# Attention probabilities turned by DMA instead of by TensorE, both halves of the values on 128 rows

## The chip, the cores and the metric

One core of one Trainium2 chip. The metric is the device time of one execution in microseconds (us); three executions of the kernel before took 1297.9 to 1298.84 us.

## The reference

128 graphs of 64 nodes with 384 features and an adjacency matrix each. A graph attention layer with 12 heads of 32 features, then two rounds of a second layer whose weights depend on the side of the diagonal, with residuals around both:

```python
h = relu(layernorm(x))
q, k, v = heads(h @ Wq + bq), heads(h @ Wk + bk), heads(h @ Wv + bv)
scores = where(adj > 0, q @ k.T / sqrt(32) + beta * adj, -9e15)
x = x + softmax(scores) @ v
h = relu(layernorm(x))
for r in range(2):
    delta = softmax(h @ h.T / sqrt(384)) * adj
    attn = delta / (sum(delta) + 1e-10)
    hl, hs, hr = h @ Wl[r].T + bl[r], h @ Ws[r].T + bs[r], h @ Wr[r].T + br[r]
    ctx = (attn * upper) @ hl + diag(attn) * hs + (attn * lower) @ hr
    h = relu(layernorm(ctx, eps=1e-12) * g[r] + b[r])
x = x + h
```

## The kernel before

The work is cut into 32 units of 4 graphs: 256 nodes, two tiles (t = 0, 1) of 128 nodes, two graphs of 64 nodes in each tile. Every matrix product is done in float16 halves: an operand is split into a high half (rounded) and a low half (what is left), and three products (low with high, high with low, high with high) are added up in PSUM.

Three stages are in flight in one pass i of the loop: the attention layer of unit i (suffix 0), the first round of unit i-1 (E) and the second round of unit i-2 (F); the output's norm of unit i-3 is done in the same pass. Each engine has its own program with a `body(i)` in which the steps stand in an order written out by hand, and semaphores join them. 36 passes run (i from -1 to 34), and 30 of them (i from 2 to 31) have all three stages.

TensorE's order in a pass, with the names used below: QK (projections of queries and keys, 54 matmuls), TE (transposes of `z1`), V (values, two tiles), TF (transposes of `c_E`), DE tile 0 (`weigh_sides` for its two graphs, `weigh_self`), S (`scores`), U (`similarity`), DF tile 0 (sides, self), DF tile 1 sides, P (`flip_probabilities`, 12 transposes of the exponentials), DF tile 1 self, DE tile 1 sides, A (`flip_attention`), DE tile 1 self, O (`attend`), CF and CE (`context`). `FILLS` and `BANKS` give each product its PSUM bank, and `wait_bank` waits for the last reader of the bank's former content.

Two shapes of stationary operand occur. The products over a full 128 columns (QK, V, self, S, P, A, O, transposes) use the whole array. The products of one graph (sides, U, C) have 64 stationary columns and go in pairs, one to rows 0 to 63 of the output, one to rows 64 to 127. Below these are called wide and narrow.

The probabilities before: `subtract_max` (GpSimd) takes the maximum off the scores `s`, `exp_scores` (ScalarE) takes the exponential in place, TensorE turns it into bank P, ScalarE copies the high half to `px_hi` in 8 pieces of 64 partitions (line 731) and VectorE the low half to `px_lo` (line 1089). `px` is block-diagonal over the two graphs, its other blocks zero from the start, so one matmul of 128 contracted rows serves both graphs.

The SyncE program issues all DMAs, in its own hand-written order, each wait holding up what stands behind it: the queries' move `qx_both` (4 DMAs), the store of the output, `x_old` from `x_mid`, the DMA transpose of `h_nat` into `hT_A` for the next unit, the next `x_ln`, `x_mid` from `x_res`, the next `x_res`, `adjs`, `adj0`. Unit i+1's input norm (`norm_stats("0")`, `inverse_root("0")`, `norm_split`, the low half of `h_nat` on GpSimd) is done in pass i.

Of the kernel before, what the change touches and what calls it, by code (L numbers as in the profile page):

```python
# [30 lines left out]
P = 128  # L31
N = 64
# [25 lines left out]
def wround(r, which):  # L58
# [15 lines left out]
BANKS = {  # L74
    "QK": (0, 1, 2), "TE": (3, 4), "V": (5, 6), "TF": (7, 0), "DE": (1, 2, 3, 3, 7, 0), "S": (4, 5, 6, 7), "U": (0,),
    "DF": (1, 2, 3, 4, 5, 6), "P": (7, 0, 1, 2), "A": (1,), "O": (2, 4), "CF": (5, 6), "CE": (7, 3),
}
PER = {}
for _fill in FILLS:
    PER[_fill[0]] = PER.get(_fill[0], 0) + 1  # L80

LAG = {"QK": 0, "V": 0, "S": 0, "P": 0, "O": 0,
# [10 lines left out]
    "qx_moved": 16 * HC, "x1_aged": 16, "x1_moved": 16, "stored": 16, "hA_turned": 16,  # L93
# [3 lines left out]
    "attn": 1, "a_hi": 1, "exp0": 2, "p_hi": 8,  # L97

    "q_lo": 6, "tE_lo": 2, "v_lo": 2, "a_lo": 1, "d_fullE": 4, "d_fullF": 4, "hsE": 2, "hsF": 2,
    "u_max": 1, "u_nmax": 1, "side_sums": 1, "easum": 1, "den": 1, "rden": 1, "diag": 1,  # L100
    "s_t": 1, "madd": 1, "s_sum": 4, "s_max": 2, "p_lo": 8, "osum": 2, "o_ready": 2,
# [5 lines left out]
    "d_loE": 4, "d_loF": 4, "tF_lo": 3, "hA_lo": 2, "am": 1, "ea": 1,  # L107
    "shift0": 1, "shift1": 1, "shiftE": 1, "rstd0": 1, "rstd1": 1, "rstdE": 1, "rstdF": 1,
    "xb": 1, "s_sub": 2, "x1": 2,
# [3 lines left out]
def build(nc, x, adj, weights, cols, rows, biases, beta, out):  # L113
    U = x.shape[0] // UG
    ctx = ExitStack()
    with ctx:
# [31 lines left out]
        v_half = [sb(f"v_{n}", [P, T, H, VC], F16) for n in ("hi", "lo")]  # L148
# [3 lines left out]
        px = [sb(f"px_{n}", [P, T, H, G, N], F16) for n in ("hi", "lo")]  # L152
        o_rsum = sb("o_rsum", [P, T, H])
        o = hT_full[:, :, :].rearrange("p c n -> p (c n)").rearrange("p (t d) -> p t d", t=T)
        x1_mid = sb("x1_mid", [P, T, D])
        x1_old = sb("x1_old", [P, T, D])

# [8 lines left out]
        am = sb("am", [P, 2 * T, 3, N])  # L166
        ea = sb("ea", [P, 2 * T, 3, N])
        side_sum = sb("side_sum", [P, 2 * T, 3])
# [19 lines left out]
        def chunks_of(*bufs):  # L188
            return [b[:, k * D:(k + 1) * D] for b in bufs for k in range(b.shape[1] // D)]
        early = chunks_of(px[0][:, :, :, :, :].rearrange("p t h g q -> p (t h g q)").bitcast(F32)[:, 0:C * D],  # L190
                          px[1][:, :, :, :, :].rearrange("p t h g q -> p (t h g q)").bitcast(F32)[:, 0:C * D],
                          qx[0].rearrange("p a b c -> p (a b c)").bitcast(F32)[:, 0:C * D])
        late = chunks_of(*(b[:, :, :].rearrange("p t d -> p (t d)") for b in (c_s["E"], c_s["F"], x1_old, x1_mid, z1)))
# [57 lines left out]
        def last_read(g, k):  # L251

            return {
                "QK": ("q_lo", 2 * k + 2), "V": ("v_lo", k + 1), "S": ("s_sum", k + 1),
                "P": ("p_lo", 2 * k + 2), "O": ("o_ready", k + 1), "TF": ("tF_hi", 2 + k),
                "TE": ("tE_lo", k + 1),
                "U": ("u_exp", 1), "A": ("a_lo", 1),
                "D" + g[1:]: (("hs" + g[1:], k // 3 + 1) if k % 3 == 2
                              else ("d_full" + g[1:], 2 * (k // 3) + k % 3 + 1)),
                "C" + g[1:]: ("c_ready" + g[1:], k + 1),  # L260
            }[g]
# [3 lines left out]
        SPECIAL_FIRST = range(-1, 3)  # L265
        LOOP = (3, U - 2)
# [12 lines left out]
        def _(sp):  # L279
            def x_rows(u):  # L280
                return x.rearrange("b n d -> (b n) d")[bass.ds(u * UN, UN), :].rearrange("(t p) d -> p t d", p=P)

# [26 lines left out]
            def body(i):  # L309
                if live(i):  # L310
# [15 lines left out]
                u = i - 1  # L326
                if live(u - 2):
                    sp.wait_ge(sem["out_ready"], due("out_ready", u - 2))
                    sp.dma_start(out.rearrange("b n d -> (b n) d")[bass.ds((u - 2) * UN, UN), :]
                                 .rearrange("(t p) d -> p t d", p=P), c_s["F"][:, :, :]).then_inc(sem["stored"], 16)  # L330

                if live(u - 1):
                    sp.wait_ge(sem["x1_aged"], due("x1_aged", u - 1))
                    sp.dma_start(x1_old[:, :, :], x1_mid[:, :, :]).then_inc(sem["x1_moved"], 16)
# [9 lines left out]
                if live(i + 2):  # L344
                    sp.dma_start(x_ln[:, :, :], x_rows(i + 2)).then_inc(sem["x_in"], 16)
                if live(u):
                    if live(u - 1):
                        sp.wait_ge(sem["x1_moved"], due("x1_moved", u - 1))
                    sp.wait_ge(sem["x1"], due("x1", u))
                    sp.dma_start(x1_mid[:, :, :], x_res[:, :, :]).then_inc(sem["x1_aged"], 16)  # L350
                if live(u + 1) and live(u):
                    sp.wait_ge(sem["x1_aged"], due("x1_aged", u))
                    sp.wait_ge(sem["z1"], due("z1", u))
                    sp.dma_start(x_res[:, :, :], x_rows(u + 1)).then_inc(sem["xres_in"], 16)
                if joint_live(i):
                    if joint_live(i - 1):
                        sp.wait_ge(sem["am"], due("am", i - 1))
                    tiles = joint_tiles(i)
                    sp.dma_start(adjs[:, joint_span(i), :],
# [788 lines left out]
```

## Time and profile before

| | |
|---|---|
| median of 3 executions | 1298.79 us |
| the profiled execution, its own time | 1297.73 us |
| its span, first to last instruction | 1296.0 us |
| mean granted TensorE clock | 0.979 of full |
| PE (TensorE matmuls) busy | 1219.9 us, 94% |
| DVE (VectorE) busy | 1055.7 us, 81% |
| POOL (GpSimd) busy | 927.4 us, 72% |
| ACT (ScalarE) busy | 810.7 us, 63% |
| DMA queue 1 | 103.19 MB, 29.6% of 16 engines |

Times are from the span's start. PE is matmuls, PEld weight loads. The chain of waits is followed back from the last instruction to whatever released each step; a view of it in a window lists its pieces in order. SPq is SyncE's issue of DMAs.

### The profile page before, as it was taken

To read this page: it belongs to the slowest core of one execution; us is meant where nothing else is said; L and a number is where in the kernel's file an instruction comes from. 1 tells how busy PE (TensorE), PEld (TensorE's weight loads), DVE (VectorE), ACT (ScalarE), POOL (GpSimd) and SP (SyncE) were. 2 spreads that over 40 slices of the span, in tenths; PEclk is the share of its full clock that TensorE was granted. 3 is DMA by queue.
4 is the path that set the end of the run, shared out by engine and by line. 5 is a ranking of instruction groups with operands and counts; after the bars stand their busy time and mean duration, and the time that the engine had idled before them with its cause. 6 is when DMAs were issued, how large, how long until landed. Compare 5 with 4: busy or idle time off the path is not lost.

```text
span 1296.0 us, 45200 instructions
## 1 busy us (share of the span) xinstructions
PE 1219.9 (94%) x16640; PEld 896.7 (69%) x16640; DVE 1055.7 (81%) x2372; ACT 810.7 (63%) x1854; POOL 927.4 (72%) x1145
## 2 busy tenths in 40 slices
PE   2489999999999999999999999999999999999884
PEld 1357777777777777777777777777777777777652
DVE  3567898888889888888888888889888888988854
ACT  4446666666766666676666667666666766666542
POOL 3356877777787777777777777787777778777654
PEclk9689999999999999999999999999999999999987
DMA  7323222323322232332223233322323332223110
GB/s 205 98 70 83 75 58 68 93 81 93 93 73 65 60 93 81 93 93 77 66 59 89 81 93 93 88 59 65 79 83 91 93 92 66 64 69 80 58 40 37
DMA packets 225142, 103.71 MB, mean 80 GB/s; under 512 B 188240, under 2 KB 216784, under 8 KB 225104
## 3 DMA queue, kind: packets, MB, share of 16 engines
q1 hardware_dynamic: 225104, 103.19, 29.6%
q8 instruction: 25, 0.41, 0.1%
q14 instruction: 13, 0.11, 0.0%
HBM read 40.25 MB, written 12.58 MB: 41 GB/s over the span
## 4 chain that ended last, share of the span: by engine, by line
PE 91%; DVE 2%; POOL 2%; SPq 2%; ACT 2%; DMA 1%; issue 1%; POOLq 0%; DVEq 0%; ACTq 0%
PE bank L424 29%; PE bank L396 21%; PE bank L386 15%; PE bank L458 5%; PE bank L477 5%; PE bank L499 4%; PE bank L488 3%; PE bank L378 3%; PE bank L411 3%; PE bank L443 1%; SPq L290 1%; DVE px_lo L1089 1%; DMA hT_A<-h_nat 1%; POOL s L834 0%; DMA z<-weights 0%
## 5 line engine op out<-in xcount | busy, mean ns | idle before, releaser
L424 PE MATMUL bank<-w_hi,hT_E 128*64 128x384 f16 x1536 | 201.7, 331 | 0.0
L424 PE MATMUL bank<-w_hi,hT_F 128*64 128x384 f16 x1536 | 200.0, 329 | 0.0
L386 PE MATMUL bank<-hT_A,w_hi 128*128 128x256 f16 x1152 | 193.3, 275 | 0.0
L386 PE MATMUL bank<-hT_A,w_lo 128*128 128x256 f16 x576 | 158.8, 276 | 24.5 <-DMA hT_A<-h_nat 24.5
L1089 DVE TENSOR_TENSOR px_lo<-bank,px_hi 64x384 f16<-64x384 f32 x256 | 142.2, 555 | 16.0 <-ACT px_hi L731 9.0
L991 DVE TENSOR_TENSOR d_full<-bank,bias_rows 128x384 f32<-128x384 f32 x256 | 133.6, 551 | 24.8 <-PE bank L424 19.1
L731 ACT CAST px_hi<-bank 64x384 f16<-64x384 f32 x256 | 121.2, 474 | 42.5 <-PE bank L488 37.0
L827 POOL TENSOR_TENSOR d_half_F<-d_full,d_half_F 128x384 f16<-128x384 f32 x128 | 115.0, 919 | 43.4 <-ACT d_half_F L620 43.4
L671 ACT ACTIVATE q_both<-bank,param_cols 128x256 f16<-128x256 f32 x96 | 41.4, 465 | 156.5 <-PE bank L386 156.5
L882 POOL TENSOR_TENSOR x_res<-x_res,param_rows 128x768 f32<-128x768 f32 x32 | 58.1, 1816 | 107.1 <-DMA x_res<-x 107.1
L424 PE MATMUL bank<-w_lo,hT_E 128*64 128x384 f16 x768 | 127.6, 329 | 0.0
L424 PE MATMUL bank<-w_lo,hT_F 128*64 128x384 f16 x768 | 127.2, 328 | 0.0
L424 PEld LDWEIGHTS bank<-w_hi,hT_E 128*64 128x64 f16 x1536 | 87.6, 111 | 51.7 <-issue 15.9
L386 PEld LDWEIGHTS bank<-hT_A,w_hi 128*128 128x128 f16 x1152 | 113.7, 99 | 13.7
L424 PEld LDWEIGHTS bank<-w_hi,hT_F 128*64 128x64 f16 x1536 | 87.7, 111 | 45.1 <-issue 10.1
L827 POOL TENSOR_TENSOR d_half_E<-d_full,d_half_E 128x384 f16<-128x384 f32 x128 | 114.6, 916 | 4.9 <-ACT d_half_E L620 4.8
L786 POOL TENSOR_SCALAR ve<-mv 128x2 f32<-128x2 f32 x64 | 20.4, 319 | 118.1 <-DVE mv L926 118.1
L396 PE MATMUL bank<-w_hi,hT_F 128*128 128x384 f16 x384 | 104.4, 327 | 0.0
L396 PE MATMUL bank<-w_hi,hT_E 128*128 128x384 f16 x384 | 104.4, 327 | 0.0
L663 ACT ACTIVATE s<-s 128x768 f32<-128x768 f32 x64 | 54.0, 844 | 74.1 <-POOL s L834 74.1
L396 PE MATMUL bank<-w_hi,hT_A 128*128 128x384 f16 x384 | 98.8, 326 | 0.0
L834 POOL TENSOR_TENSOR s<-s,s_max 128x768 f32<-128x768 f32 x64 | 93.1, 1475 | 3.2 <-DVE s_max L1014 3.2
(138 smaller groups left out, 3644.8 us busy)
## 6 DMA issues: line engine op xcount, KB each, us to landing
x_ln<-x SPq DMA_DIRECT2D x32, 384.0 KB, 3.8
x_res<-x SPq DMA_DIRECT2D x32, 384.0 KB, 3.2
qx_both<-q_both SPq DMA_DIRECT2D x128, 96.0 KB, 2.3
x_mid<-x_res SPq DMA_DIRECT2D x32, 384.0 KB, 4.2
x_old<-x_mid SPq DMA_DIRECT2D x32, 384.0 KB, 2.9
out<-c_F SPq DMA_DIRECT2D x32, 384.0 KB, 2.5
adj<-adj SPq DMA_DIRECT2D x64, 64.0 KB, 2.8
adjs<-adj SPq DMA_DIRECT2D x31, 128.0 KB, 3.1
```

Source lines behind the costliest of these rows:

```text
L386: last = nc.tensor.matmul(out_ap, wh[:, w, c, m * P:(m + 1) * P], h_[:, c, hh, node0:node0 + nodes], start=(n == 0), stop=(n == 3 * C - 1))
L396: last = nc.tensor.matmul(out_ap, h_[:, c, hh, t * P:(t + 1) * P], wh[:, w, c, :], start=(n == 0), stop=(n == 3 * C - 1))
L424: last = nc.tensor.matmul(out[side * N:(side + 1) * N, 0:D], h_[:, c, hh, at], wh[:, wround(r, which), c, :], start=(n == 0), stop=(n == 3 ...
L458: last = nc.tensor.matmul(ps(g, t)[own, 0:D], aT[:, ah, slot + t, own], d_half[stage_][:, t, gr, dh, :], start=(n == 0), stop=(n == 2))
L477: last = nc.tensor.matmul(dst, qx[qh][:, c * UG + graph, slot:slot + 2, :].rearrange("p h q -> p (h q)"), k_half[kh][:, c, graph * N:(grap ...
L663: nc.scalar.activation(s[:, t, :, :], s[:, t, :, :], ACT.Exp).then_inc(sem["exp0"], 1)
L731: nc.scalar.copy(px[0][own, t, 2 * BP * b:2 * BP * (b + 1), g, :], ps("P", n)[own, 0:BP * P].rearrange("p (h q) -> p h q", q=N))\
L827: nc.gpsimd.tensor_tensor(d_half[stage_][:, t, gr, 1, :], d_full[:, of, gr, :], d_half[stage_][:, t, gr, 0, :], ALU.subtract)\
L834: nc.gpsimd.tensor_tensor(rows_of, rows_of, s_max[:, t, :].unsqueeze(2).to_broadcast([P, PAIRS * G, N]), ALU.subtract).then_inc(sem["s_sub ...
L882: nc.gpsimd.tensor_tensor(x_res[:, :, :], x_res[:, :, :], param_rows[:, 0:1, :].to_broadcast([P, T, D]), ALU.add)\
L991: nc.vector.tensor_tensor(dst, ps(g, 3 * t + which)[:, 0:D], bias_rows[:, r, which // 2, :], ALU.add)\
L1089: nc.vector.tensor_tensor(px[1][at], ps("P", n)[own, 0:BP * P].rearrange("p (h q) -> p h q", q=N), px[0][at], ALU.subtract).then_inc(sem[" ...
```

## The change

- The probabilities are no longer turned by TensorE. `exp_scores` (ScalarE) now takes each tile's exponential twice, once in float16 into `p_nat` (high half), once in float32 in place. `probabilities_lo` (GpSimd, new) writes the low half beside it. `p_nat` holds, for each pair of heads, four blocks of 64 columns: the high halves of the two graphs outside, their low halves inside, so that a DMA transpose of each tile (`pT`, two in a pass, on SyncE's queue) puts the high and the low half of each graph above one another on the 128 rows. The 12 transposes, the bank P, the 8 copies and the 8 subtractions go.
- `v_dup` is new: four DMAs of 64 rows in a pass copy both halves of the values onto both halves of the partitions. `attend` now does, per head, two matmuls for each of two graphs with 64 stationary columns (96 narrow matmuls of 33 columns instead of 72 wide ones).
- The order of TensorE: V tile 0 goes before TE; DE tile 0 self goes behind U; DF's six products stand together; DE tile 1 sides are split, and A and O go between the first graph's and the second's.
- The input norm of unit i+2 (not i+1) is done in pass i, its `h_nat` low half now near the end of GpSimd's pass; the mask `madd` of unit i+1 too is made a pass ahead.
- The output's norm goes to a buffer `y` of its own, early in the pass, and GpSimd waits for it (`yb`) before it adds the bias to `x_res`. `x1` is kept in the rows of `out` in DRAM (a store and a load) instead of in `x_mid`.
- `weigh_adjacency` makes `m_s` (adjacency times exponential, 256 elements) and from it the three sides; `side_adjacency` goes. VectorE sums `m_s` first and the diagonal later.
- In the tail of a pass VectorE takes the statistics of F ahead of CE's sums, and GpSimd does `inverse_root("F")`, then `h_nat`, then `inverse_root("E")`.

```diff
-    [("QK", k) for k in range(3)] + [("TE", 0), ("TE", 1), ("V", 0), ("V", 1), ("TF", 0), ("TF", 1)]
-    + [("DE", k) for k in range(3)] + [("S", k) for k in range(4)] + [("U", 0)] + [("DF", k) for k in range(5)]
-    + [("P", k) for k in range(4)] + [("DF", 5), ("DE", 3), ("DE", 4), ("A", 0), ("DE", 5)]
-    + [("O", 0), ("O", 1), ("CF", 0), ("CF", 1), ("CE", 0), ("CE", 1)]
+    [("QK", k) for k in range(3)] + [("V", 0), ("TE", 0), ("TE", 1), ("V", 1), ("TF", 0), ("TF", 1)]
+    + [("DE", 0), ("DE", 1)] + [("S", k) for k in range(4)] + [("U", 0), ("DE", 2)] + [("DF", k) for k in range(6)]
+    + [("DE", 3), ("A", 0), ("O", 0), ("O", 1), ("DE", 4), ("DE", 5), ("CF", 0), ("CF", 1), ("CE", 0), ("CE", 1)]
...
# TensorE
-            def flip_probabilities(i, u):
...
+            def attend(i, u):
+                pe.wait_ge(sem["v_dup"], due("v_dup", u))
+                pe.nop(nofuse=True)
+                wait_bank(pe, i, "O", 0)
+                wait_bank(pe, i, "O", 1)
+                pe.wait_ge(sem["p_turned"], due("p_turned", u))
+                pe.nop(nofuse=True)
                 for t in range(T):
                     for h in range(H):
-                        for n, (ph, vh) in enumerate(((1, 0), (0, 1), (0, 0))):
-                            last = nc.tensor.matmul(ps("O", t)[:, h * VC:(h + 1) * VC],
-                                                    px[ph][:, t, h, :, :].rearrange("p g q -> p (g q)"),
-                                                    v_half[vh][:, t, h, :], start=(n == 0), stop=(n == 2))
+                        for half in range(2):
+                            for g in range(G):
+                                last = nc.tensor.matmul(ps("O", t)[g * N:(g + 1) * N, h * VC:(h + 1) * VC],
+                                                        pT[:, t, h // 2, g, (h % 2) * N:(h % 2 + 1) * N],
+                                                        v_dup[:, g, half, t, h, :], start=(half == 0), stop=(half == 1))
...
# ScalarE, exp_scores
+                if live(u - 1):
+                    act.wait_ge(sem["p_turned"], due("p_turned", u - 1, 16 * (t + 1)))
+                nc.scalar.activation(p_nat[:, t, :, 0:4:3, :], s[:, t, :, :].rearrange("p a (g k) -> p a g k", g=G),
+                                     ACT.Exp).then_inc(sem["p_hi"], 1)
                 nc.scalar.activation(s[:, t, :, :], s[:, t, :, :], ACT.Exp).then_inc(sem["exp0"], 1)
...
# ScalarE, body: exp_scores(0), exp_scores(1), similarity_exp, weigh_hi F 0, norm_split(i + 2), attention_scale, weigh_hi F 1
# GpSimd
+            def probabilities_lo(u, t):
+                pool.wait_ge(sem["p_hi"], due("p_hi", u, t + 1))
+                pool.wait_ge(sem["exp0"], due("exp0", u, t + 1))
...
+                nc.gpsimd.tensor_tensor(p_nat[:, t, :, 1:3, :], s[:, t, :, :].rearrange("p a (g k) -> p a g k", g=G),
+                                        p_nat[:, t, :, 0:4:3, :], ALU.subtract)\
+                    .then_inc(sem["p_lo"], 1)
...
+                if live(u0):
+                    if live(uO):
+                        pool.wait_ge(sem["yb"], due("yb", uO))
+                    pool.wait_ge(sem["xres_in"], due("xres_in", u0))
...
                 if live(u0):
                     subtract_max(u0, 0)
                     subtract_max(u0, 1)
+                    probabilities_lo(u0, 0)
+                    probabilities_lo(u0, 1)
                 if joint_live(v):
                     weigh_adjacency(v)
...
# SyncE, in pass i, behind qx, x_ln(i + 2) and the transpose of h_nat
+                if live(i):
+                    sp.wait_ge(sem["v_hi"], due("v_hi", i))
+                    sp.wait_ge(sem["v_lo"], due("v_lo", i))
+                    for g in range(G):
+                        own = slice(g * N, (g + 1) * N)
+                        for half in range(2):
+                            sp.dma_start(v_dup[half * N:(half + 1) * N, g, :, :, :, :], v_both[own, :, :, :, :])\
+                              .then_inc(sem["v_dup"], 16)
...
+                    for t in range(T):
+                        sp.wait_ge(sem["p_hi"], due("p_hi", i, t + 1))
+                        sp.wait_ge(sem["p_lo"], due("p_lo", i, t + 1))
+                        sp.nop(nofuse=True)
+                        sp.dma_start_transpose(pT[:, t, :, :, :].rearrange("p a g k -> p (a g) k"),
+                                               p_nat[:, t, :, :, :].rearrange("p a x k -> p (a x k)"))\
+                          .then_inc(sem["p_turned"], 16)
```

## Rows read from the trace of the kernel before

**Rows 1.** The page, busy time of each engine over the span.

```profile
PE 1219.9 (94%) x16640; PEld 896.7 (69%) x16640; DVE 1055.7 (81%) x2372; ACT 810.7 (63%) x1854; POOL 927.4 (72%) x1145
```

**Rows 2.** By stretch: length, busy PE, PEld, DVE, ACT, POOL; clock; DMA share, GB/s.

```profile
24.00:61.00 37.00, 18.55 (x230) 14.61 (x231) 18.88 (x39) 15.29 (x31) 7.94 (x10) 0.75 0.37 94
61.00:97.00 36.00, 29.72 (x374) 21.84 (x372) 22.98 (x53) 17.01 (x38) 21.30 (x23) 0.88 0.26 63
...
586.54:624.19 37.65, 37.65 (x522) 27.78 (x522) 32.34 (x74) 24.89 (x57) 28.70 (x36) 1.00 0.30 80
```

**Rows 3.** The chain of waits in a steady pass: start us, us, what.

```profile
586.54 6.00 PE bank L386 x54
...
596.78 3.04 PE bank L424 x36
599.82 1.57 PE bank L396 x9
601.39 2.10 PE bank L477 x72
603.49 1.26 PE bank L411 x72
604.75 2.93 PE bank L424 x36
...
612.29 1.46 PE bank L488 x12
613.75 1.46 PE bank L396 x9
...
620.31 1.81 PE bank L499 x72
```

**Rows 4.** TensorE in order of time, the 72 narrow matmuls of U.

```profile
603.42 0.76 PE L411 MATMUL bank<-hT_E 128*64 128x64 f16 x36
...
604.58 0.33 PE L424 MATMUL bank<-w_hi,hT_F 128*64 128x384 f16 x2
```

**Rows 5.** GpSimd in order of time, the same pass (start us, us).

```profile
597.23 0.44 POOL L786 TENSOR_SCALAR ve<-mv 128x2 f32<-128x2 f32 x1 [2.08 <-DVE mv L926]
...
599.91 1.93 POOL L847 TENSOR_TENSOR hT_F<-hT_full,hT_F 128x256 f16<-128x256 f32 x3
...
603.59 1.79 POOL L827 TENSOR_TENSOR d_half_E<-d_full,d_half_E 128x384 f16<-128x384 f32 x2
...
607.09 2.90 POOL L834 TENSOR_TENSOR s<-s,s_max 128x768 f32<-128x768 f32 x2
609.95 1.81 POOL L807 TENSOR_TENSOR ea<-am,u_s 128x768 f32<-128x768 f32 x1
```

**Rows 6.** ScalarE in order of time, the same pass.

```profile
598.86 0.58 ACT L704 ACTIVATE hT_F<-bank,param_cols 128x256 f16<-128x256 f32 x1
...
602.22 0.70 ACT L599 ACTIVATE h_nat<-x_ln,shift,rstd 128x384 f16<-128x384 f32 x1
...
604.02 0.69 ACT L602 ACTIVATE x_ln<-x_ln,shift,rstd 128x384 f32<-128x384 f32 x1
605.25 0.21 ACT L627 ACTIVATE u_nmax<-u_max 128x4 f32<-128x4 f32 x1 [0.54 <-DVE u_max L942]
...
606.57 0.21 ACT L634 ACTIVATION_READ_ACCUMULATOR u_s<-bank,u_nmax 128x1 f32 x1
608.59 0.84 ACT L663 ACTIVATE s<-s 128x768 f32<-128x768 f32 x1 [1.80 <-POOL s L834]
...
610.77 0.91 ACT L620 CAST d_half_F<-d_full 128x384 f16<-128x384 f32 x2
...
616.80 1.28 ACT L646 ACTIVATE attn<-ea,rden 128x128 f32<-128x128 f32 x4
```

**Rows 7.** DMA issues: what, queue, count, median us from issue to landing.

```profile
hT_A<-h_nat SPq DMA_TRANSPOSE x32, 3.2
```

**Rows 8.** The chain of waits in the first two passes.

```profile
17.65 6.72 DMA hT_A<-h_nat
...
73.67 4.12 POOL bias_rows L856
```

More of the change, by code:

```diff
@@ L147, in build @@
         qx = [qx_both[:, half * C * UG:(half + 1) * C * UG, :, :] for half in range(2)]
-        v_half = [sb(f"v_{n}", [P, T, H, VC], F16) for n in ("hi", "lo")]
+        v_both = sb("v_both", [P, 2, T, H, VC], F16)
+        v_half = [v_both[:, half, :, :, :] for half in range(2)]
         s = sb("s", [P, T, PAIRS, P])
         s_max = sb("s_max", [P, T, PAIRS * G])
-        px = [sb(f"px_{n}", [P, T, H, G, N], F16) for n in ("hi", "lo")]
+        p_nat = sb("p_nat", [P, T, PAIRS, 2 * G, N], F16)
+        pT = sb("pT", [P, T, PAIRS, G, P], F16)
+        v_dup = sb("v_dup", [P, G, 2, T, H, VC], F16)
         o_rsum = sb("o_rsum", [P, T, H])
         o = hT_full[:, :, :].rearrange("p c n -> p (c n)").rearrange("p (t d) -> p t d", t=T)
-        x1_mid = sb("x1_mid", [P, T, D])
         x1_old = sb("x1_old", [P, T, D])
+        y = sb("y", [P, T, D])
         z1 = sb("z1", [P, T, D])
@@ L325, in body @@
                         load_weight(n)
[L326 to L334, printed above, removed]
+                if live(i + 2) and not is_first(i + 2):
+                    sp.wait_ge(sem["hA_lo"], due("hA_lo", i + 1))
+                    sp.dma_start(x_ln[:, :, :], x_rows(i + 2)).then_inc(sem["x_in"], 16)
                 if live(i + 1):
@@ L366, in _ @@
+                if live(i + 2) and not is_first(i + 2):
+                    sp.wait_ge(sem["madd"], due("madd", i + 1))
+                    load_adj0(i + 2)
+                if live(i):
+                    sp.wait_ge(sem["x1"], due("x1", i))
+                    sp.dma_start(out_rows(i), x_res[:, :, :]).then_inc(sem["x1_saved"], 16)
             iterations(sp, body)
@@ L520, in body @@
                 if live(u0):
[L521 to L523 removed]
+                    values(i, 1)
                 if live(uF):
@@ L775, in zero_fill @@
                 for half in range(2):
-                    nc.gpsimd.memset(qx[half].rearrange("p a b c -> p (a b c)").bitcast(F32), 0.0)
-                for half in range(2):
-                    last = nc.gpsimd.memset(px[half][:, :, :, :, :].rearrange("p t h g q -> p (t h g q)").bitcast(F32),
-                                            0.0)
+                    last = nc.gpsimd.memset(qx[half].rearrange("p a b c -> p (a b c)").bitcast(F32), 0.0)
                 last.then_inc(zeroed, 1)
@@ L894, in body @@
                             .then_inc(sem["x1"], 1)
+                if live(uE):
+                    weigh_lo("E", uE, 1, (1,))
+                if live(u0):
                     inverse_root("1", u0)
+                if live(uF):
+                    inverse_root("F", uF)
+                if live(i + 2):
+                    for t in range(T):
+                        pool.wait_ge(sem["hA_full"], due("hA_full", i + 2, t + 1))
+                        pool.wait_ge(sem["hA_hi"], due("hA_hi", i + 2, t + 1))
+                        if live(i + 1):
+                            pool.wait_ge(sem["hA_turned"], due("hA_turned", i + 1))
+                        nc.gpsimd.tensor_tensor(h_nat[:, :, 1, t, :], x_ln[:, t, :].rearrange("p (c d) -> p c d", c=C),
+                                                h_nat[:, :, 0, t, :], ALU.subtract).then_inc(sem["hA_lo"], 1)
                 if live(uE):
                     inverse_root("E", uE)
-                if live(uF):
-                    inverse_root("F", uF)
             iterations(pool, body)
```

381 lines of the change are left out of this document (175 added, 206 removed).

## The prediction

> **What bounds the kernel now.** I read the page's busy shares first, then the busy time by stretch, then the chain of waits inside one steady pass. TensorE is busy for 94% of the span, the next engine for 81% [rows 1]. In the steady stretch TensorE is busy for all of the 37.65 us of a pass, at the full granted clock (level 2.4 GHz), while VectorE, GpSimd and ScalarE have 5, 9 and 13 us to spare [rows 2]. The chain of that pass holds nothing but TensorE's products, one behind the other [rows 3]. So 30 passes cost what TensorE's work costs, and only what changes that work, or makes TensorE wait, moves the time. The first two passes are different: 73 us with 48 us of TensorE work, at granted clocks of 0.75 and 0.88 [rows 2]; there the chain runs through the other engines.
>
> **TensorE's work in a steady pass.** Four terms.
>
> 1. P goes: 12 transposes, 1.46 us [rows 3]. Their successors on other engines (copies and subtractions of `px`) were off the path, since those engines have time to spare [rows 2]; their going is worth nothing by itself here.
>
> 2. O was 72 wide matmuls of 33 columns in 1.81 us, 25.1 ns each [rows 3]. It becomes 96 narrow ones of 33 columns in pairs. No row shows this form. The nearest is U, narrow with 64 columns: 72 start within 1.16 us (603.42 to 604.58), 16.1 ns each [rows 4]. So 96 cost 1.55 us if the number of columns doesn't matter below 64. Bounds: if it mattered in proportion, 0.80 us (33/64 of that); if the pairs didn't overlap, 96 at O's old 25.1 ns, 2.41 us. Wide products went from 29.2 ns with 64 columns (S, 2.10 us for 72) to 25.1 with 33, hardly less [rows 3], so I take 1.55.
>
> The Trainium skill (TensorEngine Tiling, Instruction Overhead) says that a matmul of very few columns takes as long as one of about 60; with S and O the trace agrees roughly (25.1 against 29.2 ns), and by the page as by my row O would be about 1.55 us.
>
> 3. Changes between wide and narrow. The same work costs more right behind such a change: 36 matmuls of the sides take 3.04 us behind a wide product and 2.93 behind the narrow U; nine of a self product take 1.57 behind narrow sides and 1.46 behind the wide P [rows 3]. That is 0.11 us for each change, in either direction. Before, a pass has ten: into DE, self, (S is wide) U, (DF sides narrow) self, DF sides, P, DE sides, A, C, QK. After, it has fourteen: DE sides, S, U, self, DF sides, self, DF sides, self, DE side, A, O, (second DE side narrow) self, C, QK. Four more, 0.46 us with a little rounding up. Bounds 0 and 0.9.
>
> The Trainium skill (TensorEngine Tiling, Key Properties) states that changing the tiling mode, not just the tile, drains TensorE. It speaks against this change, and the trace agrees (3.04 against 2.93 us). By a reading without it the pass would be 0.46 us shorter.
>
> 4. What is only put elsewhere (V, DE self, DF) costs TensorE the same.
>
> Sum: -1.46 - 1.81 + 1.55 + 0.46 = -1.26, a pass of 36.39 us. Over 30 passes -37.8 us.
>
> **Whether TensorE gets its input in time.** I lay the new pass out from its start T = 0. QK to T 6.0 and V, TE, TF to 10.24 as before (596.78 less 586.54); DE sides to 13.28, S 15.5, U 16.75, DE self 18.3, DF 27.5, first DE side 29.1, A, O from 29.7 [rows 3], with the changes above.
>
> The probabilities. ScalarE ends TF's six operations at T 12.9 (598.86 + 0.58 less 586.54) [rows 6]. GpSimd then has the last `hT_F` piece (1.93/3 = 0.65), `inverse_root("0")` (597.23 to 599.91: 2.7), two `weigh_lo` (1.8), two `subtract_max` (2.9, the first at 19.5) [rows 5]: T 20.95. ScalarE does two exponentials of 0.84 for each tile [rows 6]: done at 21.2 and 22.9. `probabilities_lo` isn't in the trace. It has 768 elements like `subtract_max` (1.45 each) and like `ea` (1.81); I take 1.8, and tile 1 is done at 21.2 + 3.6 = 24.8 [rows 5]. The transpose of `h_nat`, of the same 128 x 1536 elements, lands 3.2 us after its issue [rows 7]: T 28.0, against 29.7. It is hidden with 1.7 us to spare; without that cover each microsecond late costs 30.
>
> The attention of E and F has less. `similarity_exp` follows the exponentials on ScalarE (605.25 to 606.78: 1.5), then `weigh_hi` F (0.91), `norm_split` (602.22 to 604.71: 2.5), `attention_scale` (1.28) [rows 6]: 22.9 + 6.2 = 29.1. Flipping wants it at 29.1: nothing to spare. But `inverse_root("0")` took 2.7 us beside VectorE's output norm (the 4 operations of T 10.5 to 12.6), which now runs while GpSimd waits for `yb`; I expect nearer 1.5, so about 1 us to spare. `ea` comes at 24.8 + 0.65 + 1.81 = 27.3, ahead of it [rows 5].
>
> GpSimd's own load: two `probabilities_lo` are 3.6 more, `am` becomes a quarter or third of its 1.8; 28.7 us [rows 2] becomes about 31 of 36.4. It fits, but its share is 85%, and it stands between O and the next stage as before. Ahead of DF's low halves it now has 5.4 us more (two low halves, `m_s`, less the bias add); these were ready by 613.5, 13 us before C.
>
> SyncE's queue: four `v_dup` DMAs, two transposes, the `x1` store and load, less two moves of `x1`. The transposes of `p_nat` wait in the queue behind `v_dup`, the output's store and `adjs`, all of which can go by about T 16, 7 us before the first is wanted. Behind them stand `adj0` and the store of `x1`, wanted in the next pass. DMA share is 0.30 [rows 2]; the extra 1.6 MB a pass raises it by half. No cost.
>
> The next input's chain, a pass ahead, takes the transpose of `h_nat` and `norm_split` out of anything that QK could wait for. It wasn't waited for in the steady chain, so it gains nothing there.
>
> **First and last passes.** Of 24.7 us without TensorE work in the first two, the bias scaling on GpSimd (4.12) [rows 8] now comes while QK runs, and `norm_split` (2.5 in each pass) no longer stands ahead of the exponentials. Against that stand two exponentials (1.7), the low half (1.8) and a landing of 3.2 in a pass with little TensorE work to cover them, for the 8 copies and 8 subtractions. The bounds are 0 and 14 us gained; I take 7. In the two draining passes F's statistics and `inverse_root("F")` now stand ahead of E's: 1.5 us lost.
>
> Sum against the profiled execution's 1297.73 us: -37.8 - 7 + 1.5 = 1254.4. The median of three is 1.06 us above that execution, so 1255.
>
> **The rivals.**
>
> A, as above: TensorE alone sets the pass, 1255 us (1244 to 1266 for the first passes and the changes between shapes). Chance 0.52.
>
> B, TensorE waits a little in each pass, or O costs more. The place is A, where by the slow `inverse_root` nothing is to spare, or DE at T 10.24, whose `hT_E` hangs on `inverse_root("E")`, now behind `h_nat`. 0.8 us a pass is 24 us: 1279. O without overlap of its pairs (0.86 more) gives 1281, and looks the same from outside. For it: the long chain of ScalarE and GpSimd work. Against: VectorE's load falls. Chance 0.28.
>
> C, the other side: the turned probabilities come late. O waits for both tiles' transposes at once. The first transpose of the run, beside other loads, took 6.72 us [rows 8]. If a `p_nat` transpose took that, the second would land at T 31.5, 1.8 us late: 30 x 1.8 = 54, so 1309; if the second also had to wait for the first, 36.4 and far more. It decides from 1.44 us of waiting a pass ((37.8 + 5.5)/30), that is from 6.3 us between issue and landing, or from GpSimd being 3.1 us later. Against it: 3.2 us is the median of 32. Chance 0.08.
>
> D, O falls with its columns to 0.80 us: 0.75 x 30 = 22.5 less, 1233. Wide matmuls didn't do so. Chance 0.12.
>
> **Range and chances.** About 0.2% either way is what a measurement can tell from no change. A, most of B and the upper half of D give 1236 to 1284. B ends below 1296, so slower is C and a remainder of B that grows (0.09), the same is 0.03, faster 0.88.
>
> **What the profile after would show.** The steady pass 36.4 us long with TensorE busy for all of it; no bank L488; O's 96 matmuls in about 1.5 us and the self products all at 1.57; ScalarE's exponentials 4 in a pass at 0.84; `probabilities_lo` 1.45 to 1.8 us; the transposes of `p_nat` landing 3.2 us after issue and before T 29. The prediction is wrong if the chain shows DMA pT, ACT attn or DVE hT_E between TensorE's pieces, if O is far from 1.5 us, or if the changes between shapes cost nothing.

## The result and the profile after

The change makes the kernel faster by 1.7%: 1275.73 us (4 runs, 1274.68 to 1276.77) against 1298.53 (4 runs, 1297.90 to 1298.84), ratio 0.9828 with a 95% interval of 0.9815 to 0.9840. Forecast was 1255 us, range 1236 to 1284. The direction and the range held, but of the 43 us forecast only 23 came. The profiled execution took 1276.22 us, its span 1274.4.

The page's busy shares after; TensorE is still first, VectorE has fallen and GpSimd has risen, as against [rows 1]:

```profile
PE 1181.5 (93%) x17024; PEld 845.6 (66%) x17024; DVE 956.1 (75%) x2116; ACT 732.7 (57%) x1662; POOL 967.8 (76%) x1207
```

Busy time by stretch after (length; PE, PEld, DVE, ACT, POOL; granted clock; DMA share; GB/s), the first two passes and a steady one, to be read beside [rows 2]:

```profile
25.00:61.70 36.70, 13.16 (x144) 10.03 (x144) 19.20 (x34) 15.45 (x29) 13.36 (x15) 0.75 0.57 128
61.70:97.70 36.00, 25.02 (x347) 18.98 (x347) 16.89 (x41) 14.07 (x31) 21.66 (x23) 0.78 0.57 106
...
471.93:508.40 36.47, 36.47 (x533) 25.88 (x534) 29.17 (x66) 22.46 (x51) 29.81 (x38) 1.00 0.53 127
```

The steady pass shown is 36.47 us of TensorE alone; the 29 passes from 2 to 30 took 36.60 on average, because in some of them TensorE waits a little. The chain of waits in it, the lines that answer to [rows 3] (L412 is QK, L450 sides, L422 self and values, L503 S, L437 U, L469 the flip A, L525 O, L484 C):

```profile
471.93 6.00 PE bank L412 x54
...
482.17 3.05 PE bank L450 x36
485.21 2.21 PE bank L503 x72
...
488.68 1.57 PE bank L422 x9
...
501.06 0.59 PE bank L469 x4
501.65 1.63 PE bank L525 x96
503.28 1.48 PE bank L450 x18
...
506.33 2.07 PE bank L484 x24
```

The columns are start, duration and what it was. P is gone, O (stationary operand `pT`, the 96 narrow products) costs 1.63 us with its change of shape (1.66 by my terms), S behind the narrow sides costs 2.21 instead of 2.10, and every self product 1.57.

The chain in the first two passes is another matter:

```profile
41.71 5.37 DMA x_ln<-x
...
48.48 0.92 DVE s L1033 x2
...
57.97 3.71 DMA pT<-p_nat
...
61.77 2.76 PE bank L525 x96
...
75.73 6.53 DMA x_ln<-x
```

VectorE waits for a load of `x_ln` and only then adds up the scores (L1033); in the next pass the same load is in the chain again. In the timeline VectorE had been idle for 9.3 us when the first of them landed. `pT` lands 3.7 us after its issue with nothing over it, and O then takes 2.76 us.

Where the 21.6 us between the two spans lie, from the starts of the QK pieces in the two chains:

| stretch | before | after | difference |
|---|---|---|---|
| start to the first QK | 24.50 | 25.79 | +1.3 |
| QK of pass 0 to QK of pass 2 | 72.63 | 79.60 | +7.0 |
| 29 passes, 2 to 30 | 1091.76 | 1061.40 | -30.4 |
| QK of pass 31 to the end | 107.11 | 107.61 | +0.5 |

### The profile page after: what moved, and what is told of

It reads as the page before. It is cut to its first block, busy times and chain, and to the rows that moved or that the text cites. A ratio compares the mean times of both kernels' runs of the same rounds, so it can differ in the third digit from the quotient of the medians.

```text
span 1274.4 us, 45805 instructions
## 1 busy us (share of the span) xinstructions
PE 1181.5 (93%) x17024; PEld 845.6 (66%) x17024; DVE 956.1 (75%) x2116; ACT 732.7 (57%) x1662; POOL 967.8 (76%) x1207
## 4 chain that ended last, share of the span: by engine, by line
PE 88%; DVE 3%; DMA 2%; SPq 2%; POOL 2%; issue 1%; ACT 1%; POOLq 0%; DVEq 0%; ACTq 0%
PE bank L450 30%; PE bank L422 22%; PE bank L412 14%; PE bank L503 5%; PE bank L484 5%; PE bank L525 4%; PE bank L437 3%; PE bank L404 3%; PE bank L469 1%; SPq L298 1%; DMA x_ln<-x 1%; DMA pT<-p_nat 1%; DMA hT_A<-h_nat 1%; POOL p_nat L851 0%; POOL x_res L904 0%
## 5 line engine op out<-in xcount | busy, mean ns | idle before, releaser
L1014 DVE TENSOR_TENSOR d_full<-bank,bias_rows 128x384 f32<-128x384 f32 x256 | 139.4, 554 | 101.2 <-PE bank L450 100.6
L450 PE MATMUL bank<-w_hi,hT_E 128*64 128x384 f16 x1536 | 207.3, 331 | 8.4 <-DVE c_E L1014 5.9
L450 PE MATMUL bank<-w_hi,hT_F 128*64 128x384 f16 x1536 | 200.7, 330 | 0.0
L412 PE MATMUL bank<-hT_A,w_hi 128*128 128x256 f16 x1152 | 193.4, 275 | 0.0
L412 PE MATMUL bank<-hT_A,w_lo 128*128 128x256 f16 x576 | 158.9, 276 | 25.8 <-DMA hT_A<-h_nat 25.8
L644 ACT CAST d_half_E<-d_full 128x384 f16<-128x384 f32 x128 | 64.1, 512 | 136.6 <-DVE d_full L1014 136.6
L450 PE MATMUL bank<-w_lo,hT_E 128*64 128x384 f16 x768 | 131.1, 329 | 0.0
L450 PEld LDWEIGHTS bank<-w_hi,hT_E 128*64 128x64 f16 x1536 | 94.6, 111 | 52.9 <-issue 25.1
L450 PE MATMUL bank<-w_lo,hT_F 128*64 128x384 f16 x768 | 127.2, 328 | 0.5 <-issue 0.5
L450 PEld LDWEIGHTS bank<-w_hi,hT_F 128*64 128x64 f16 x1536 | 87.5, 110 | 54.9 <-issue 20.0
L412 PEld LDWEIGHTS bank<-hT_A,w_hi 128*128 128x128 f16 x1152 | 113.9, 99 | 13.7
L689 ACT ACTIVATE p_nat<-s 128x768 f16<-128x768 f32 x64 | 53.9, 843 | 111.2 <-POOL s L843 111.0
L851 POOL TENSOR_TENSOR p_nat<-s,p_nat 128x768 f16<-128x768 f32 x64 | 104.7, 1656 | 10.3 <-ACT s L691 10.0
L422 PE MATMUL bank<-w_hi,hT_F 128*128 128x384 f16 x384 | 104.7, 328 | 0.0
L422 PE MATMUL bank<-w_hi,hT_E 128*128 128x384 f16 x384 | 104.7, 328 | 0.0
L422 PE MATMUL bank<-w_hi,hT_A 128*128 128x384 f16 x384 | 103.9, 326 | 0.0
L613 ACT ACTIVATE z<-x_res,shift,rstd 128x384 f32<-128x384 f32 x64 | 41.8, 700 | 102.1 <-POOL shift L812 102.1
L412 PEld LDWEIGHTS bank<-hT_A,w_lo 128*128 128x128 f16 x576 | 56.9, 99 | 41.6 <-issue 34.9
```

Of the source, the lines that this page charges most:

```text
L412: last = nc.tensor.matmul(out_ap, wh[:, w, c, m * P:(m + 1) * P], h_[:, c, hh, node0:node0 + nodes], start=(n == 0), stop=(n == 3 * C - 1))
L422: last = nc.tensor.matmul(out_ap, h_[:, c, hh, t * P:(t + 1) * P], wh[:, w, c, :], start=(n == 0), stop=(n == 3 * C - 1))
L450: last = nc.tensor.matmul(out[side * N:(side + 1) * N, 0:D], h_[:, c, hh, at], wh[:, wround(r, which), c, :], start=(n == 0), stop=(n == 3 ...
L644: nc.scalar.copy(d_half[stage_][:, t, gr, 0, :], d_full[:, of, gr, :])\
L689: nc.scalar.activation(p_nat[:, t, :, 0:4:3, :], s[:, t, :, :].rearrange("p a (g k) -> p a g k", g=G), ACT.Exp).then_inc(sem["p_hi"], 1)
L851: nc.gpsimd.tensor_tensor(p_nat[:, t, :, 1:3, :], s[:, t, :, :].rearrange("p a (g k) -> p a g k", g=G), p_nat[:, t, :, 0:4:3, :], ALU.subt ...
```

## The experiments

The comparisons are with runs of the kernel before on the same chip. The pass is the distance between QK pieces in the steady stretch. Those with an interval were timed in several executions, the others in one, so a difference of one or two us in their time says little; their pass is read from 29 repetitions in the trace.

**1. The load of `x_ln` ahead of the queries' move**

```diff
             def body(i):
...
+                if live(i + 2) and not is_first(i + 2):
+                    sp.wait_ge(sem["hA_lo"], due("hA_lo", i + 1))
+                    sp.dma_start(x_ln[:, :, :], x_rows(i + 2)).then_inc(sem["x_in"], 16)
                 if live(i):
                     sp.wait_ge(sem["q_lo"], due("q_lo", i, 3))
...
-                if live(i + 2) and not is_first(i + 2):
-                    sp.wait_ge(sem["hA_lo"], due("hA_lo", i + 1))
-                    sp.dma_start(x_ln[:, :, :], x_rows(i + 2)).then_inc(sem["x_in"], 16)
```

> The kernel after, with the load of x_ln(i + 2) issued ahead of the queries' move on SyncE's queue. Theory 1 (the miss is in the first two passes, where VectorE's statistics of unit i + 2 stand ahead of the score sums and wait for a load that is queued behind the queries' move, in pass 0 behind nine weight loads too): the first two passes shrink from 79.6 to about 70 us, the steady pass stays 36.5, the time is about 1267 (1264 to 1270). Theory 2 (they are long because the transposes' landing and the two exponentials have no TensorE work over them): they stay above 77 us, the time above 1272.

Measured: 1263.35 us, ratio to before 0.9733 (0.9720 to 0.9746), 12.4 us below the change as it was made. The first two passes took 70.81 us. VectorE's idle time at this load fell from 39.3 us in the whole execution to 4.1. The steady pass fell too, from 36.60 on average to 36.49, where 36.5 had been expected. The chain of pass 0 in its trace:

```profile
42.64 3.83 DMA z<-weights
...
46.49 1.35 ACT w_hi L604 x3
47.84 0.35 ACT p_nat L689
...
53.41 3.83 DMA pT<-p_nat
...
57.33 2.77 PE bank L525 x96
```

Theory 1 holds. The weights' load and split, which held the exponentials in the kernel before too, are what is left ahead of them, and O starts at 57.3 instead of 61.8. The 3.8 us of the transposes' landing are uncovered in pass 0, as theory 2 had it, but that is the smaller part. The small waits of the steady passes ahead of DE's sides are nearly gone, which the expectation had not named: with the load earlier, the statistics, and behind them GpSimd, are earlier. Which link of that sequence does it was not tried alone.

What is left is not small. Pass 2 starts at 97.19 in this run, in the kernel before at 97.13: the gain that had been forecast for these passes still isn't there. In the kernel before, pass 0 went from the first exponential to O in 6.5 us, here it takes 9.5 (47.84 to 57.33), and O itself 2.77 instead of 2.21. The two lines of the kernel before:

```profile
52.25 0.84 ACT s L663
...
58.75 2.21 PE bank L499 x72
```

**2. DE tile 0's self product back ahead of the scores**

```diff
-    + [("DE", 0), ("DE", 1)] + [("S", k) for k in range(4)] + [("U", 0), ("DE", 2)] + [("DF", k) for k in range(6)]
+    + [("DE", 0), ("DE", 1), ("DE", 2)] + [("S", k) for k in range(4)] + [("U", 0)] + [("DF", k) for k in range(6)]
...
                     weigh_sides(i, "DE", "E", 0, 0, range(G))
+                    weigh_self(i, "DE", "E", 0, 0)
```

> The kernel after, with DE tile 0's self product back ahead of the scores: two changes between wide and narrow fewer in a pass. Theory 1 (each change costs 0.11 us): steady pass 36.47 to 36.24 us, time about 1268. Theory 2 (what stands behind sides is slower for another reason): pass unchanged, 1276. The scores come 1.57 us later, so the attention's flip has nearly nothing to spare; if it waits, the chain shows ScalarE's attn and the pass is longer by as much.

Measured: 1270.66 us in one run, pass 36.39 us. The chain of waits of this kernel, from DE's sides to DF's first:

```profile
624.30 0.08 issue
624.38 3.12 PE bank L450 x36
...
629.07 2.10 PE bank L503 x72
...
632.43 2.93 PE bank L450 x36
```

S is back at 2.10 and DF's first sides, now behind the narrow U, at 2.93: the two changes saved 0.23 us. Against that, DE's sides waited 0.15 us (0.08, and 3.12 instead of 3.05). 36.47 - 0.23 + 0.15 is the 36.39 measured. Theory 1 holds for what a change costs; the pass that it expected, 36.24, was missed by the wait ahead of DE.

**3. DF's self products together as well**

```diff
-    + [("DE", 0), ("DE", 1), ("DE", 2)] + [("S", k) for k in range(4)] + [("U", 0)] + [("DF", k) for k in range(6)]
+    + [("DE", 0), ("DE", 1), ("DE", 2)] + [("S", k) for k in range(4)] + [("U", 0)] + [("DF", k) for k in (0, 1, 3, 4, 2, 5)]
...
                     for t in range(T):
                         weigh_sides(i, "DF", "F", 1, t, range(G))
-                        weigh_self(i, "DF", "F", 1, t)
+                    for t in range(T):
+                        weigh_self(i, "DF", "F", 1, t)
```

`nth` counts by the order of `FILLS`, and VectorE's `weigh_full` follows it.

> As the run before, and DF's two self products behind all four of its sides: two more changes fewer, ten in a pass as in the kernel before. Theory 1: steady pass 36.0 us, time about 1261. Theory 2: 1276. A wait at the flip would show as ScalarE's attn in the chain.

Measured: 1263.91 us, ratio 0.9735 (0.9720 to 0.9750), pass 36.19 to 36.20 us. Neither theory's number: the flip waits. The next run has the same pass and shows it.

**4. All three, and TE ahead of the values' first tile**

```diff
-    [("QK", k) for k in range(3)] + [("V", 0), ("TE", 0), ("TE", 1), ("V", 1), ("TF", 0), ("TF", 1)]
+    [("QK", k) for k in range(3)] + [("TE", 0), ("TE", 1), ("V", 0), ("V", 1), ("TF", 0), ("TF", 1)]
```

TensorE's and ScalarE's orders follow.

> All of the three runs before, and the transposes TE ahead of the values' first tile again, so that hT_E is ready 1.5 us sooner than DE's sides want it. If all three theories hold: first two passes about 70 us, steady pass 36.0 without the 0.1 us of waiting ahead of DE, time about 1250 (1246 to 1256). If only the first passes' theory holds: 1267; if only the changes' theory: 1261.

Measured: 1256.26 us, ratio 0.9673 (0.9659 to 0.9687). First two passes 70.3 us, as expected; pass 36.20, not 36.0, and the time just above the 1246 to 1256 expected. The pass is that of run 3, so neither the earlier load nor TE's new place takes anything off it here. The chain of a steady pass leaves TensorE at the scores; here is its part through GpSimd and ScalarE to the flip (L469):

```profile
623.72 1.48 POOL s L843
...
631.97 0.95 ACT attn L669 x3
...
633.06 0.63 PE bank L469 x4
```

**5. `norm_split` ahead of the exponentials**

```diff
+                early_split = not isinstance(i, int) or i >= 2
+                if live(i + 2) and early_split:
+                    norm_split(i + 2)
                 if live(u0):
                     exp_scores(u0, 0)
                     exp_scores(u0, 1)
```

> As the fourth run (all together), and from pass 2 on ScalarE's norm_split ahead of the exponentials, in time that it spends waiting for GpSimd (4.6 us before the first exponential). Theory 1 (the steady pass of 36.19 us is 36.0 of TensorE's work and 0.2 of waiting at the flip for ScalarE's attn, 2.5 us of which is norm_split): pass 36.0 us with nothing but TensorE in its chain, time about 1250. Theory 2 (a change costs less than 0.11 us, and 36.2 is TensorE's own work): 1256.

Measured: 1254.63 us, ratio 0.9672 (0.9658 to 0.9685), pass 36.19 to 36.20. This is the fastest version, 3.3% below the kernel before, and not to be told from the fourth run. The forecast of 36.0 failed: with ScalarE's queue cleared, `attn` waited for GpSimd instead, as its chain shows ahead of the flip:

```profile
627.39 1.82 POOL ea L830
...
629.85 0.95 ACT attn L669 x3
...
630.93 0.63 PE bank L469 x4
```

Two sequences, one on ScalarE and one on GpSimd, were equally long.

**6. The kernel before with a third of P**

```diff
-                        for pp in range(BP):
+                        for pp in range(1):
                             last = nc.tensor.transpose(ps("P", 2 * t + b)[:, pp * P:(pp + 1) * P],
```

> The kernel before, with one transpose per bank of P instead of three (4 instead of 12; the probabilities of two thirds of the heads are then whatever the bank held). Its copies and subtractions of px stay. If P is worth its TensorE time alone: 8 x 0.11 = 0.88 us a pass less, pass 36.77 us, time about 1270. If VectorE or ScalarE were the bound behind it: 37.65 and 1298.

Measured: 1298.19 us in one run, pass 37.6 us. TensorE had 0.87 us less to do and next to nothing (0.02 us a pass) came of it. The chain of this kernel ahead of the flip:

```profile
617.48 1.29 ACT attn L646 x4
...
618.90 0.63 PE bank L443 x4
```

The flip (L443) waited for `attn`, which stood behind the 8 copies of `px` on ScalarE: 613.50 to 617.45 in its timeline. In the kernel before `attn` was done at 618.08 (616.80 and 1.28, [rows 6]) and the flip started at 618.26: 0.18 us between them, which the chain does not show. Of these, 0.14 pass in run 6 too between the end of `attn` and the flip, so hardly anything was to spare. The flip took back 0.64 of the 0.87 us (TensorE idle for 0.60, and 0.63 us for the flip instead of 0.59). The other 0.21 were lost ahead of C (L458: 0.14 us of waiting, and 2.14 us instead of 2.07). Its inputs came at 622.6, `aT` from VectorE and the low half of `d_half_F` from GpSimd, and both stand behind VectorE's 8 subtractions of `px` (614.88 to 619.54). My "worth nothing by itself" was wrong.

**7. O on half its columns**

```diff
+                                c0 = 0 if is_first(u) else 16
-                                                        v_dup[:, g, half, t, h, :], start=(half == 0), stop=(half == 1))
+                                                        v_dup[:, g, half, t, h, c0:], start=(half == 0), stop=(half == 1))
```

> The kernel after, with O's 96 narrow matmuls on 17 columns instead of 33 (the first 16 of each head's 32 outputs are left out, save in unit 0). If columns below 64 don't matter: O stays 1.63 us, the pass 36.5, the time 1276. If they mattered in proportion: O about 0.9 us, 1253.

Measured: 1274.27 us in one run, passes of 36.46 to 36.94 us, 36.57 on average (36.60 in the change). O stands in its chain with 1.62 us (at 207.91, for example), against 1.63. O's busy time in all, first of the kernel after, then of this one (its two rows together are 56.4 us):

```profile
L525 PE MATMUL bank<-v_dup,pT 128*64 128x33 f16 x3072 | 56.5, 186 | 22.8 <-DMA pT<-p_nat 22.8
```

```profile
L526 PE MATMUL bank<-v_dup,pT 128*64 128x17 f16 x2976 | 53.6, 178 | 1.0 <-DMA pT<-p_nat 1.0
L526 PE MATMUL bank<-v_dup,pT 128*64 128x33 f16 x96 | 2.8, 216 | 21.4 <-DMA pT<-p_nat 21.4
```

So in this form 17 columns cost what 33 do, and rival D is out: its 0.80 us needed the cost to fall with the columns.

**8. The low halves late**

```diff
+                if joint_live(v):
+                    weigh_adjacency(v)
+                if live(u0):
                     probabilities_lo(u0, 0)
                     probabilities_lo(u0, 1)
-                if joint_live(v):
-                    weigh_adjacency(v)
```

> The kernel after, with GpSimd's weigh_adjacency (2.5 us, and its wait for ScalarE's u_s) ahead of probabilities_lo, so that the probabilities are turned about 5.3 us later. In the kernel after they land 2.2 us before O wants them. If a late landing costs one for one beyond that: 3.1 us a pass, time about 1370 at most, less what the earlier attention gives back; the chain shows DMA pT. If something else covers it: under 1300.

Measured: 1437.09 us in one run, steady passes of 41.1 to 43.0 us. That is more than was forecast for the wait alone. The chain of this kernel around O:

```profile
597.34 3.93 DMA pT<-p_nat
...
601.41 2.75 PE bank L525 x96
604.16 2.90 PE bank L450 x18
607.06 1.72 PE bank L422 x9
```

TensorE idled for 3.64 us ahead of O, and then O took 2.75 us instead of 1.63, the narrow sides 2.90 instead of 1.48 and self 1.72 instead of 1.57, 2.7 us more: over 601.40 to 610.85 the granted clock was 0.69, a mixture of the levels 1.2 and 2.4 GHz. Rival C's mechanism is real, and here 3.64 us of waiting cost 6.3.

**9. A third of P, and `attention_scale` ahead of the copies**

```diff
+                if joint_live(v):
+                    attention_scale(v)
                 if live(u0):
                     for n in range(2 * T):
                         act.wait_ge(filled["P"], nth("P", u0, n))
```

Its old place behind them goes; P is as in run 6.

> The kernel before with a third of P's transposes (as the sixth run: two thirds of the heads' probabilities are what the bank held), and ScalarE's attention_scale ahead of the 8 copies of px instead of behind them. Theory 1 (the 0.88 us taken from P came back as a wait at the flip, because the copies stood ahead of attn on ScalarE): the pass falls from 37.63 to between 36.8 and 37.2 us, the time to 1270 to 1285, and the flip doesn't wait. Theory 2 (another chain holds the pass at 37.6): 1298.

Measured: 1356.52 us, pass 39.7 us. A miss, and no test of theory 1: `attn` now made the copies wait. Two groups of instructions from its timeline (start, duration; in brackets the idle time ahead and what ended it):

```profile
640.42 1.28 ACT L646 ACTIVATE attn<-ea,rden 128x128 f32<-128x128 f32 x4 [2.14 <-issue]
641.61 3.93 ACT L733 CAST px_hi<-bank 64x384 f16<-64x384 f32 x8
```

ScalarE stood for 2.14 us; the view names no releaser, but `attn` reads `rden`, which VectorE had done at 640.34. Then ScalarE copied, VectorE subtracted behind it, and the pass grew by 2.1 us. The copies had no room in either order.

**10. The self product behind DF's six**

Run 5 with DE tile 0's self product behind DF's, so that the scores come 1.57 us earlier against the flip:

```diff
-    + [("DE", 0), ("DE", 1), ("DE", 2)] + [("S", k) for k in range(4)] + [("U", 0)] + [("DF", k) for k in (0, 1, 3, 4, 2, 5)]
+    + [("DE", 0), ("DE", 1)] + [("S", k) for k in range(4)] + [("U", 0)] + [("DF", k) for k in (0, 1, 3, 4, 2, 5)] + [("DE", 2)]
```

> As the fifth run, but DE tile 0's self product stands behind DF's six instead of ahead of the scores: still ten changes, while the scores come 1.57 us earlier against the flip. Theory 1 (TensorE's own work is 36.0 us at ten changes; the fifth run's other 0.2 is the chain from the scores to the flip, 11.9 us on VectorE, GpSimd and ScalarE, which leaves 1.3 us to spare here): pass 36.0 us, chain of TensorE alone, time about 1249. Theory 2: 36.2 and 1255 again.

Measured: 1258.12 us, ratio 0.9692 (0.9678 to 0.9705), pass 36.36. A miss as to time. The flip no longer waits, but C (L484) does, as the last two pieces of a pass in its chain show:

```profile
639.52 1.58 PE bank L484 x18
641.10 0.08 issue
641.18 0.68 PE bank L484 x6
```

C takes 2.34 us instead of 2.07 and DE's sides 3.12 instead of 3.05. What C waited for is E's last low half, which GpSimd had done at 641.03, behind its two adds to `x_res`. Without these 0.34 the pieces add up to 36.0, TensorE's own work at ten changes, as theory 1 had it.

**11. Six changes**

Run 10 with both of E's self products ahead of the flip, and E's tile 1 sides, O and C behind it, all narrow. VectorE and GpSimd follow, and in the same edit the statistics and the `inverse_root` of E go back ahead of those of F, as in the kernel before, and some banks change, so this run doesn't test the changes of shape alone.

```diff
-    + [("DE", 3), ("A", 0), ("O", 0), ("O", 1), ("DE", 4), ("DE", 5), ("CF", 0), ("CF", 1), ("CE", 0), ("CE", 1)]
+    + [("DE", 5), ("A", 0), ("DE", 3), ("DE", 4), ("O", 0), ("O", 1), ("CF", 0), ("CF", 1), ("CE", 0), ("CE", 1)]
```

> As the run before, but all of E's tile 1 is regrouped too: both self products of E behind DF's, then the flip, then E's sides of tile 1, O and C, all narrow. Six changes in a pass. By 0.11 us each the pass is 36.0 - 0.46 = 35.55 us if nothing waits, time about 1235. Against it: O ends 2.4 us later in the pass, so z1 and shift_E come later in the next; a wait at TE or DE would show as z, c_E or hT_E in the chain and give back up to all of it.

Measured: 1271.38 us, ratio 0.9795 (0.9781 to 0.9808), pass 36.8. The chain of the whole steady stretch is a ring through the other engines, with no piece of TensorE in it. Three of its links:

```profile
608.35 1.97 POOL x_res L906 x2
...
623.73 1.30 POOL hT_F L884 x2
...
631.70 1.29 POOL p_nat L853
```

So with the other engines in this order, what fewer changes of shape would have given back did not come; 35.55 us was not reached, and that another order would reach it was not tried.

**12. A third of P and half of `px`**

```diff
-                    for n in range(2 * T):
+                    for n in range(0, 2 * T, 2):
                         act.wait_ge(filled["P"], nth("P", u0, n))
```

The same loop on VectorE is cut likewise.

> The kernel before with a third of P's transposes (as the sixth run) and only 4 of the 8 copies and 4 of the 8 subtractions of px (the probabilities of half the heads are left out: constants stand in their place). Theory 1 (what was taken from P in the sixth run came back as a wait at the flip, since the 8 copies stood between P and attn on ScalarE; so P and the copies had to go together): pass 36.77 us, chain of TensorE alone, time about 1270. Theory 2 (the sixth run's pass was held by something else): pass 37.6 us, 1298.

Measured: 1270.10 us in one run, pass 36.77 us. The chain of this kernel from the third of P (L489) to the flip (L443):

```profile
601.26 0.59 PE bank L489 x4
601.85 1.46 PE bank L396 x9
603.31 3.05 PE bank L424 x36
606.36 0.59 PE bank L443 x4
```

There is no gap between them: the chain holds TensorE alone, and the pass is the 36.77 us of theory 1. Together with run 6 this shows that the kernel before was held by things of nearly the same length: TensorE, and what the copies and subtractions behind P hold up. Run 12 halves both, so it doesn't share the effect out between them; run 6 shows 0.64 us at the flip, behind the copies, and 0.21 at C, behind the subtractions.

## Why the prediction was right or wrong

**The steady pass was forecast nearly right.** 36.39 us against 36.47 of TensorE's work and 36.60 on average. P went with 1.46 us; O came to 1.63 with its change of shape; the changes cost what was forecast (runs 2 and 10). Of the 6.2 us that 30 passes gave less than the 37.8 forecast (if pass 31 gained as much as its neighbours), some 2.4 are 0.08 us a pass more work, the rest are waits of 0.13 us a pass, ahead of DE's sides in the passes read, and 0.5 and 0.7 us in passes 3 and 4. These waits are rival B's second place, with a fraction of its price; one of the prediction's own signs of being wrong, DVE `hT_E` in the chain, does show in pass 3 (at 151.21). B's first place, the flip, did not wait in the change itself.

The 0.08 us are a slip in my sum: P's 1.46 us held one of the ten changes of shape. In run 12, four transposes take 0.59 us and eight fewer save 0.87, which is 0.11 each and 0.15 over. I took P off with its change and then counted four more changes, where the pieces that stay pay for five more: 0.11 too little. O without its change, 0.03 cheaper than my 1.55, gives a part back.

Of the changes of shape, the rule that changing the tiling mode drains TensorE (the Trainium skill, TensorEngine Tiling (Array Packing), Key Properties) agrees with the traces as to the sign: 3.05 against 2.93 us and 2.21 against 2.10, in both directions. The size I had from the rows of before.

**The step that failed is the one on the first and last passes.** I took 7 us of gain out of 0 to 14; it was a loss of 8.3 (1.3 to the first QK, 7.0 in the first two passes): 15.3 of the 21.7 us by which the span missed, and outside the step's own bounds. I had listed what leaves those passes and what comes in by the new route of the probabilities, and had called the next input's chain free because nothing waited for it in the steady chain. But VectorE works in order. Its statistics of unit i+2 stand ahead of the score sums and wait for a load that SyncE issues behind the queries' move and, in pass 0, behind nine weight loads. In the steady pass that costs VectorE 0.7 us of idling; in pass 0 it idled 9.3. Run 1 takes only this away and makes the two passes 8.8 us shorter (79.6 to 70.8, 1.8 less than in the kernel before), and the whole 12.4. The bias scaling did leave the path as forecast.

That explains the loss, but not why the 7 us of gain are missing in run 1 as well. There the new route, two exponentials, two low halves and 3.8 us of landing of `pT` with nothing over it, takes 3.0 us longer in pass 0 than copies and subtractions did, and O another 0.6 behind an idle TensorE. I had listed these terms and still took the middle of my bounds, without laying the two passes out; what the same route costs in pass 1 was not taken apart. The draining passes cost 1.7 us (0.5 longer, and 1.2 that pass 31 should have saved), forecast 1.5. That the total stayed inside the range is owed to the range's width, which had been set by rivals B and D, and not to this step.

**A sentence that was wrong without showing in the time:** that the end of the copies and subtractions of `px` was worth nothing by itself. Runs 6 and 12 show that most of what P gave would have come back as waits at the flip and at C had the copies and subtractions stayed: 0.85 of 0.87 us did. The number was right, since the change takes both away; the reason was not. I had read a chain without gaps as if nothing else stood close behind it, and ScalarE's 13 us to spare in a pass [rows 2] as room.

**The input in time.** These are the rows of after for the laid-out pass, whose T = 0 is 471.93 (GpSimd in order of time):

```profile
485.69 0.23 POOL L801 TENSOR_SCALAR ve<-mv 128x2 f32<-128x2 f32 x1
...
487.12 1.79 POOL L836 TENSOR_TENSOR d_half_E<-d_full,d_half_E 128x384 f16<-128x384 f32 x2
488.87 3.07 POOL L843 TENSOR_TENSOR s<-s,s_max 128x768 f32<-128x768 f32 x2
492.27 3.26 POOL L851 TENSOR_TENSOR p_nat<-s,p_nat 128x768 f16<-128x768 f32 x2 [0.33 <-ACT s L691]
```

The low halves were done at T 23.6 (forecast 24.8) and landed 3.9 us later, at about 27.5 (28.0), with 2.2 us to spare (1.7). `attn` was done at T 27.8, and the flip came at 29.1: 1.3 us to spare, forecast 1. `inverse_root("0")` took 1.4 us (485.69 to 487.12) instead of 2.7 [rows 5], with VectorE's output norm out of its way. In the kernel before, the same four operations for another stage, with no such work on VectorE beside them, took 1.5 us (588.69 to 590.17). No run moved the output norm alone. Both traces agree with the Trainium skill (SBUF — State Buffer, Who interferes with whom), by which a VectorE instruction with two SBUF inputs and a GpSimd one that reads SBUF get in each other's way.

**The other rivals.** C was 2.2 us away, and would have cost more for each microsecond than I priced it (run 8). D is out (run 7). The DMA share rose from 0.30 to 0.53, more than by half. `hT_A` now lands 4.4 us after its issue instead of 3.2, and in the steady pass nothing waited for it. It isn't the share: in run 1, at a share of 0.52, it lands after 3.2 us again, and what run 1 takes away is the load of `x_ln` right ahead of it in the queue.

## What to carry to other kernels

Before costing something at nothing because the steady chain doesn't wait for it, ask what stands behind it in order on its engine, and lay out the first passes separately: a load without urgency, put ahead of urgent work on an in-order engine, cost here 12.4 us, more than half of what the forecast missed. A chain that shows one engine alone doesn't say how close the next chain is; compare each input's ready time, and what the handing over takes, with the moment of its use, as 618.08 and 0.14 with 618.26 here. When work is taken from the bounding engine, take what follows it on the others too.

## What the runs showed of the hardware

- Changing between products with 128 and with 64 stationary columns cost 0.11 to 0.12 us each way on TensorE (2.10 to 2.21 us, and 2.93 to 3.05; run 2 and the kernel after).
- Matmul pairs with 64 stationary columns cost the same with 17 and 33 moving columns: 1.62 and 1.63 us for 96, 56.4 and 56.5 us of busy time for all 3072.
- In run 8, 3.64 us of idling in mid-stream were followed by 9.45 us at a granted clock of 0.69, in which the same products took 2.7 us more. 0.60 us of idling ahead of the flip in run 6 were followed by none (O behind it 1.81 us, as before).
- A DMA transpose of 128 x 1536 float16 elements landed 3.9 us after issue with two back to back (`pT`), 3.2 when it was alone in the kernel before, and 4.4 in the kernel after, with a load issued right ahead of it; with that load elsewhere (run 1) it was 3.2 again.
